# A four-layer network on one core: pairs of scan states added on VectorE, and layer 2's frequency stage rebuilt from column transforms and 32-row and 32-column matmuls

### What does this kernel compute?

```python
# layer 0
h = a_t * h + b_t                              # 16 states for each channel and point
y = einsum('bds,bs->bd', h, c_t)               # summed over the states
...
fused = einsum('bchw,oc->bohw', out_c, fuse_w) + fuse_b
x = x + (fused - mean) * rsqrt(var + EPS)      # instance norm
# layer 1
wt = relu(gamma * (x.mean((2, 3)) @ w1.T - rm) * rsqrt(rv + EPS) + beta) @ w2.T + b2
out = depthwise_conv3x3(x, wt, masked) + bias
# layer 2
xf = fft2(layernorm(x, n1_g, n1_b))
h = gelu(stack([xf.real, xf.imag], -1) @ fc1_w.T + fc1_b) @ fc2_w.T + fc2_b     # 2 -> 16 -> 2
x = x + ifft2(complex(h[..., 0], h[..., 1])).real
out = gelu(layernorm(x) @ mlp1_w.T + mlp1_b) @ mlp2_w.T + mlp2_b + x
# layer 3
y = gelu(window_product(layernorm(x), w_sed)) @ proj_w + proj_b
x = x + y
x = x + gelu(layernorm(x) @ fc1_w + fc1_b) @ fc2_w + fc2_b
```

### What was edited?

In `scan`, for `ADDED[n]` of the 24 steps of a piece in the loop (22, 24, 10, 24, 24 and 8 in the six slices), VectorE adds the two states' products and TensorE takes one matmul instead of two. In layer 2 a new stage `columns` makes the forward column transform with one matmul for each chunk, `frequencies` runs the network alone in four steps for a chunk (two for the last), each with three matmuls of 32 rows into three banks, one GELU over the three banks and three matmuls of 128 by 32 into three partition ranges of one bank, and then makes the inverse column transform with one matmul for each chunk. The biases of layer 2's first norm and of layer 3's projection become a row of ones under a matmul's operand instead of VectorE additions. The instance norm moves to the end of the block before; layer 2 and 3's units, the piece whose convolution TensorE takes, and the due times are cut anew.

```diff
+        def states_added(n):
+            dve.wait_ge(product, added.index(n) + 1)
+            nc.vector.tensor_tensor(k.hw[:, n % 3, 0, :], k.hw[:, n % 3, 0, :], k.hw[:, n % 3, 1, :],
+                                    ALU.add).then_inc(times_c, 1)
 
...
-            for sub in range(2):
+            for sub in range(1 if n in added else 2):
                 last = nc.tensor.matmul(piece.acc[m][:, 0:TT], k.t["ident"][:], k.hw[:, n % 3, sub, :],
-                                        start=p == 0 and sub == 0, stop=p == NS // 2 - 1 and sub == 1)
+                                        start=p == 0 and sub == 0, stop=p == NS // 2 - 1 and (sub == 1 or n in added))
...
+def instance_norm(k, ended, ready):
...
+        yield INSTANCE[0]
+        sp.wait_ge(ended.stored, 16)
+        after(sp, ready, "channels")
         sp.dma_start(fused, k.d["fused"]).then_inc(loaded, 16)
...
+def pooled_taps(k, b, ready):
...
-                dve.wait_ge(scaled, j + 1)
-                nc.vector.tensor_tensor(part, part, row(b, 6), ALU.add).then_inc(shifted, 1)
...
-                             k.xn[:, 2 * n:2 * n + 2, :].rearrange("p w c -> p (w c)"), start=True, stop=True).then_inc(mm, 1)
+                             k.bias_below_xn[:, 2 * n:2 * n + 2, :].rearrange("p w c -> p (w c)"), start=True, stop=True).then_inc(mm, 1)
...
+def columns(k, ready):
...
+    def tensor(pe):
+        for n, (c0, cols, _) in enumerate(CHUNKS):
+            yield n / 14
...
+            if n >= 4:
+                pe.wait_ge(moved, n - 3)
+            nc.tensor.matmul(k.P[0:96, n % 4, 0:cols], k.t["col_f"][:], k.Rb[:, c0:c0 + cols], start=True, stop=True).then_inc(mm, 1)
+
+    def scalar(act):
+        for n, (c0, cols, _) in enumerate(CHUNKS):
+            yield (n + 1) / 14
+            act.wait_ge(mm, n + 1)
+            nc.scalar.activation(k.spec[:, c0:c0 + cols], k.P[0:96, n % 4, 0:cols], ACT.Copy).then_inc(moved, 1)
...
+def frequencies(k, ready, first, end, since):
+    nc = k.nc
+    hid_mm, gel, acc_mm, got, inv_mm, moved, out = k.sems(7)
     chunks = CHUNKS[first:end]
-    steps = [(j, s, g) for j, (_, _, ns) in enumerate(chunks) for s in range(ns) for g in range(GRP)]
+    steps = [(j, s, g) for j, (_, _, ns) in enumerate(chunks) for s in range(ns) for g in range(2)]
     ends = {j: n for n, (j, _, _) in enumerate(steps)}
-    END = len(steps) + 1.0
-    NB = 4
+    END = len(steps) + .5 + .3 * len(chunks)
     before = dict(ready)
-    ready["summed"] = (got, len(chunks))
+    ready["summed"] = (moved, len(chunks))
     def tensor(pe):
         def hidden(n):
             j, s, g = steps[n]
             c0, cols, _ = chunks[j]
-            if n >= 3:
-                pe.wait_ge(gel, n - 2)
-            nc.tensor.matmul(k.P[:, n % 3, 0:cols], k.G[:, s, g * 128:g * 128 + 128], k.Rb[:, c0:c0 + cols],
-                             start=True, stop=True).then_inc(hid_mm, 1)
+            at = (2 * s + g) * 128
+            for t in range(TILES):
+                if n >= 1 and t == 0:
+                    pe.wait_ge(gel, n)
+                last = nc.tensor.matmul(k.P[:, t, 0:cols], k.W1[32 * t:32 * t + 32, at:at + 128], k.spec[32 * t:32 * t + 32, c0:c0 + cols],
+                                        start=True, stop=True)
+            last.then_inc(hid_mm, 1)
         yield 0
-        after(pe, before, "first_back")
+        after(pe, before, "columns")
         hidden(0)
-        hidden(1)
         for n, (j, s, g) in enumerate(steps):
             yield n / END
-            if n + 2 < len(steps):
-                hidden(n + 2)
+            if n + 1 < len(steps):
+                hidden(n + 1)
             cols, ns = chunks[j][1:]
             pe.wait_ge(gel, n + 1)
             if j >= 1 and s == 0 and g == 0:
                 pe.wait_ge(got, j)
-            nc.tensor.matmul(k.P[0:96, 3, 0:cols], k.V[:, s, g, :], k.fh[:, n % NB, 0:cols],
-                             start=(s == 0 and g == 0), stop=(s == ns - 1 and g == GRP - 1)).then_inc(acc_mm, 1)
-
-    last_step = {n: j for j, n in ends.items()}
+            for t in range(TILES):
+                last = nc.tensor.matmul(k.P[32 * t:32 * t + 32, 3, 0:cols], k.W2[:, 2 * s + g, :], k.fh[:, n % 2, t, 0:cols],
+                                        start=(s == 0 and g == 0), stop=(s == ns - 1 and g == 1))
+            last.then_inc(acc_mm, 1)
+        for n, (c0, cols, _) in enumerate(chunks):
+            yield (len(steps) + .3 * n) / END
+            pe.wait_ge(got, n + 1 if n < 3 else len(chunks))
+            if n >= 4:
+                pe.wait_ge(moved, n - 3)
+            nc.tensor.matmul(k.P[0:96, n % 4, 0:cols], k.t["col_i"][:], k.Rb[:, c0:c0 + cols], start=True, stop=True).then_inc(inv_mm, 1)
     def scalar(act):
-        def summed(j):
-            c0, cols, _ = chunks[j]
-            act.wait_ge(acc_mm, ends[j] + 1)
-            nc.scalar.activation(k.spec[:, c0:c0 + cols], k.P[0:96, 3, 0:cols], ACT.Copy).then_inc(got, 1)
-
         for n, (j, s, g) in enumerate(steps):
-            yield max(0, n - 1) / END
+            yield n / END
             cols = chunks[j][1]
             act.wait_ge(hid_mm, n + 1)
-            if n >= NB:
-                act.wait_ge(acc_mm, n - NB + 1)
-            nc.scalar.activation(k.fh[:, n % NB, 0:cols], k.P[:, n % 3, 0:cols], ACT.Gelu,
+            if n >= 2:
+                act.wait_ge(acc_mm, n - 1)
+            nc.scalar.activation(k.fh[:, n % 2, :, 0:cols], k.P[:, 0:TILES, 0:cols], ACT.Gelu,
                                  bias=k.t["fc1b"][:, 0:1]).then_inc(gel, 1)
-            if n - 2 in last_step:
-                summed(last_step[n - 2])
-        for j in range(len(chunks)):
-            if ends[j] + 2 >= len(steps):
-                summed(j)
+            if n >= 1 and ends[steps[n - 1][0]] == n - 1:
+                summed(act, steps[n - 1][0])
+        yield len(steps) / END
+        summed(act, len(chunks) - 1)
+        for n, (c0, cols, _) in enumerate(chunks):
+            yield (len(steps) + .3 * (n + 1)) / END
+            act.wait_ge(inv_mm, n + 1)
+            nc.scalar.activation(k.spec[:, c0:c0 + cols], k.P[0:96, n % 4, 0:cols], ACT.Copy).then_inc(moved, 1)
+    def summed(act, j):
+        c0, cols, _ = chunks[j]
+        act.wait_ge(acc_mm, ends[j] + 1)
+        nc.scalar.activation(k.Rb[:, c0:c0 + cols], k.P[0:96, 3, 0:cols], ACT.Copy).then_inc(got, 1)
...
-                last = nc.tensor.matmul(k.P[0:96, n % 4, 0:C], k.yg[:, kc, w, :], k.t["proj"][:, kc, :],
+                last = nc.tensor.matmul(k.P[0:96, n % 4, 0:C], yg[:, w, :] if kc == 0 else k.yg[:, 1, w, :],
+                                        k.t["proj"][:, 0, :] if kc == 0 else k.t["proj"][0:96, 1, :],
                                         start=kc == 0, stop=kc == 1)
...
-UNITS = (["norm_conv", "masked", "rows"] + ["freq"] * 13 + ["rows_inv", "norm_2"] + ["mlp"] * 6
+UNITS = (["pooled", "masked", "rows", "columns"] + ["freq"] * 13 + ["rows_inv", "norm_2"] + ["mlp"] * 6
          + ["norm_3", "transform", "products"] + ["correct"] * 16 + ["project", "norm_4"] + ["mlp_out"] * 6)
-CUTS = (0, 6, 13, 20, 27, 44, len(UNITS))
-SHARES = ((9.6, 24.8, 6.9, 34.6, 34.8, 0),
-          (0, 100, 0.2),
-          (1.3, 26.6, 20, 18.1, 36.8, 0),
-          (2.8, 48.3, 10.6, 15.4, 41.8, 0.9),
-          (2.1, 149.9, 19, 0),
-          (0, 14, 97.7, 2.8))
-LAG = (0.035, 0.003, 0.026, 0.04, 0.059, 0.006)
-BEND = (0.21, 0, 0.21, -0.32, -0.06, 0.37)
-SIDE = ((0, 45, 46.3, 6.5),
-        (0, 45, 48.2, 5),
-        (7.8, 55.4, 42.4, 5),
-        (12.4, 44.9, 50.8, 0),
-        (0, 45, 50, 2.5),
-        (3, 57.2, 60.3, 2.2))
-CONV_ON_PE = (0,)
+CUTS = (0, 7, 15, 22, 28, 45, len(UNITS))
+SHARES = ((10.7, 20, 14.2, 24.8, 10, 24.6, 0),
+          (0.8, 86.1, 4.1),
+          (1.3, 26.6, 21.2, 10.5, 36.8, 2.4),
+          (2.4, 48.3, 10.6, 13.5, 41.8, 2.3),
+          (0.1, 122.3, 47, 0),
+          (0, 14, 129.1, 4.7))
+LAG = (0.034, -0.006, 0.044, 0.043, 0.088, 0.008)
+BEND = (-0.02, -0.47, 0.19, -0.32, -0.26, 0.33)
+SIDE = ((2.3, 45, 44.2, 6.5),
+        (0, 50.5, 48.2, 4.9),
+        (4.1, 48.1, 41.2, 2.7),
+        (15.5, 44.9, 50.8, 0),
+        (1.2, 35.6, 50, 5.4),
+        (0, 48.2, 52, 4.6))
+ADDED = (22, 24, 10, 24, 24, 8)
+INSTANCE = (0.548, 0.692, 0.911)
+CONV_ON_PE = (3,)
...
-    k.together(*piece_streams(k, work, ps[0], ps[NT - 1], (ps[1], 1)))
+    k.together(*piece_streams(k, work, ps[0], ps[NT - 1], (ps[1], 1)), instance_norm(k, ps[NT - 1], {}))
...
+        if n == NT - 1 and scanned is not None:
+            pieces.append(instance_norm(k, ps[NT - 1], ready))
```

More of the change, by code:

```diff
@@ L38 @@
 KH = 25
-GRP = 6
+TILES = 3
 HID = 16
@@ L117, in dft_constants @@
         row_i[a * 48:a * 48 + 48, a * 48:a * 48 + 48] = inv
[L119 to L124, removed]
+    col = np.concatenate([np.stack([cos, -sin], 1), np.stack([sin, cos], 1)])
+    col = col.reshape(96, 2, 3, 16).transpose(0, 2, 1, 3).reshape(96, 96)
+    spread1 = np.zeros((3, 2, 16, 2, 2, 8))
```

(132 more changed lines are left out.)

142 lines of the change are left out of this document (60 added, 82 removed).

### Where does the old version spend its time?

The page is one execution under the profiler, slowest core; times in us unless marked ns, Lnnn a source line. Parts: engine busy times, 40 slices in busy tenths (PEclk is TensorE's granted clock), DMA queues, the critical chain, the costliest instruction groups (busy, mean ns, idle before and its releaser), DMA issues. The chain is left out here.

```text
span 9555.7 us, 85286 instructions
## 1 busy us (share of the span) xinstructions
PE 7845.0 (82%) x30314; PEld 4979.6 (52%) x30314; DVE 6736.8 (70%) x9698; ACT 4709.8 (49%) x7615; POOL 1029.4 (11%) x1262
## 2 busy tenths in 40 slices
PE   5666888888879798797987788788887979877979
PEld 3232445654457445563456544565445744565458
DVE  6999668766787757876688766876678775783131
ACT  2444664456544475355753466445654457532421
POOL 1222001110111100110011100101101110010000
PEclk7888998999989899898998899998988989988989
DMA  2222112122121212212112211212112121121010
GB/s 73 72 67 74 49 51 63 50 59 53 50 68 48 71 39 54 65 47 66 51 52 64 61 52 51 64 45 61 53 50 68 49 70 43 49 66 33 21 37 16
DMA packets 195346, 518.87 MB, mean 54 GB/s; under 512 B 16078, under 2 KB 75098, under 8 KB 189114
## 3 DMA queue, kind: packets, MB, share of 16 engines
q1 hardware_dynamic: 194906, 513.20, 19.7%
HBM read 435.28 MB, written 77.86 MB: 54 GB/s over the span
## 5 line engine op out<-in xcount | busy, mean ns | idle before, releaser
L753 PE MATMUL psum<-scan_work,ident 128*128 128x384 f32 x4608 | 1920.7, 544 | 550.1 <-DVE scan_work L705 549.6
L720 DVE TENSOR_TENSOR_SCAN scan_work<-decay,state,scan_work 128x384 f32<-128x384 f32 x2304 | 2208.1, 999 | 2.4
L745 POOL COPY state<-scan_work 128x2 f32<-128x2 f32 x1152 | 1003.7, 871 | 7302.9 <-DVE scan_work L720 7302.9
L700 DVE TENSOR_TENSOR scan_work<-delta_u,b_and_c 128x768 f32<-128x768 f32 x1152 | 1089.5, 946 | 814.4 <-PE psum L753 633.9
L753 PEld LDWEIGHTS psum<-scan_work,ident 128*128 128x128 f32 x4608 | 915.0, 209 | 1273.6 <-DVE scan_work L705 744.0
L661 ACT ACTIVATE decay<-delta,A 128x384 f32<-128x384 f32 x2304 | 1226.8, 603 | 686.5 <-DVE scan_work L720 445.4
L705 DVE TENSOR_TENSOR scan_work<-scan_work,b_and_c 128x768 f32<-128x768 f32 x1152 | 1098.3, 953 | 104.5 <-DMA arena<-in_x 71.1
L1344 PE MATMUL psum<-arena,fc_idft 128*96 128x368 f32 (+1 forms) x2400 | 962.7, 485 | 102.0 <-ACT arena L1361 84.7
L1329 PE MATMUL psum<-arena,dft_fc 96*128 96x368 f32 (+1 forms) x2400 | 979.4, 494 | 69.9 <-PEq L220 61.3
L1361 ACT ACTIVATE arena<-psum,fc1b 128x368 f32<-128x368 f32 (+1 forms) x1200 | 656.8, 567 | 617.7 <-PE psum L1329 602.4
L1598 PEld LDWEIGHTS psum<-arena 96*96 96x96 f32 x6016 | 757.8, 164 | 117.2 <-issue 94.2
(11 more groups left out here) (161 smaller groups left out, 8913.5 us busy)
## 6 DMA issues: line engine op xcount, KB each, us to landing
b_and_c<-bc_scratch SPq DMA_DIRECT2D x384, 768.0 KB, 5.2
arena<-w_hat_scratch SPq DMA_DIRECT2D x8, 2304.0 KB, 13.5
arena<-w_minus_scratch SPq DMA_DIRECT2D x40, 432.0 KB, 4.1
fused_scratch<-gates SPq DMA_DIRECT2D x48, 288.0 KB, 2.9
arena<-fused_scratch SPq DMA_DIRECT2D x8, 1728.0 KB, 15.6
arena<-in_x SPq DMA_DIRECT2D x8, 1728.0 KB, 21.2
spec_in_scratch<-arena SPq DMA_DIRECT2D x48, 288.0 KB, 3.5
arena<-spec_out_scratch SPq DMA_DIRECT2D x16, 864.0 KB, 10.1
```

What stands on the lines that cost most here:

```text
L700: nc.vector.tensor_tensor(k.hw[:, n % 3, :, :], piece.du[:, m, :].unsqueeze(1).to_broadcast([128, 2, TT]), k.bc[:, p % 2, 0, :, :], ALU.mu ...
L720: nc.vector.tensor_tensor_scan(k.hw[:, n % 3, sub, :], k.a[:, n % DEEP, sub, :], k.hw[:, n % 3, sub, :], k.state[:, at:at + 1], ALU.mult, ...
L745: nc.gpsimd.tensor_copy(k.state[:, m * NS + 2 * p:m * NS + 2 * p + 2], k.hw[:, n % 3, :, TT - 1]).then_inc(kept, 1)
L753: last = nc.tensor.matmul(piece.acc[m][:, 0:TT], k.t["ident"][:], k.hw[:, n % 3, sub, :], start=p == 0 and sub == 0, stop=p == NS // 2 - 1 ...
```

### How fast was the old version?

| what | before |
| --- | --- |
| time, median of three runs | 9562.0 us |
| the profiled execution's own time | 9557.61 us |
| span of its records | 9555.7 us |
| TensorE matmuls busy | 7845.0 us (82%) |
| VectorE busy | 6736.8 us (70%) |
| ScalarE busy | 4709.8 us (49%) |
| GpSimd busy | 1029.4 us (11%) |
| DMA | 518.87 MB, mean 54 GB/s |

### What happened to the run time?

The edit saved 5.8% of the run time.

The changed kernel took 9010.6 us (median of three runs, 9000.74 to 9010.97) against 9562.0 us: a ratio of 0.942 (95% interval 0.9399 to 0.9441), 551 us less.

The account below looks back on a forecast made before the run. The prediction took TensorE as the bound where the change acts most and VectorE in the MLP-to-products slice. About 120 us for each of seven images and 80 for the last gave 9562 - 840 - 80 = 8640 us, between 8430 and 8990.

Parts of the forecast that it names:

- this mechanism: In layer 2's frequencies: three matmuls on different partition ranges run side by side, leaving about 126 matmul times, some 100 us.
- 120 us for each of seven images: Gain per image: 35 to 40 us in three TensorE-bound slices, little in the VectorE-bound one, 10 to 15 in the others.
- TensorE's relief in the frequencies, 140 us an image: Layer 2's frequencies: 243 us an image of TensorE matmuls fall to some 100 us, about 140 us less.
- The added pairs, 93 us an image more: In the scan: 112 matmuls an image spared at 0.83 us, 93 us, for 55 to 60 us of VectorE additions.
- 35 to 40 us less in each of three slices, 10 to 15 in the others: Time saved per loop image in the three slices TensorE bounded, and in those neither TensorE-bound nor VectorE-bound.
- VectorE or ScalarE become the limit: Beside a scan, VectorE and ScalarE were to become the limit after the change; ScalarE staying near 85 us an image.
- Little in the slice that VectorE bounds: MLP-to-products slice, VectorE busy 171.45 of 190 us: additions about balanced by folded biases and moved convolution, so little gain.
- The last image, 80 us: Last image, nothing running beside its frequencies: 80 us less, with its instance norm moved ahead.
- not to 135: Last image's frequencies: steps of over 2 us, ending near 135 us instead of 198 us.
- The instance norm moved ahead: Named as part of the last image's 80 us gain, with no size of its own.

### Why was the prediction wrong in size, and right in direction?

The main cause of the 551 us is that three matmuls on separate partition ranges run side by side. With only that taken away, the three put on the same 32 rows or the same 32 output partitions, the kernel took 9618.9 us, 608 us more than with it and more than before the change. A group of three then took 2.12 us before the GELU and 2.04 us after it, against 0.89 and 0.82 us side by side, at the full clock. The prediction forecast a gain and took this mechanism as the likely one, and that held; its sum, 8640 us, was 371 us too low, and its range ended 21 us below the time.

The measured factor is 2.12 / 0.89 = 2.4 for the 32-row groups and 2.04 / 0.82 = 2.5 for the 32-column groups. The Trainium skill's page "TensorE: Matmul & The Clock Gate" gives 2.38 for three tiles of 32 columns, in its section "Why this matters for your kernels"; the trace's 2.5 is near it.

The step that failed is the one from TensorE's relief to time in the loop. The prediction took 140 us an image off TensorE in the frequencies and 93 us more through the added pairs, took TensorE for the limit of three slices, and came to 120 us for each of seven images. An image gained 65 us. The pairs gave nothing, because VectorE's additions took back what the spared matmuls gave, and the slices were not TensorE's throughout. (The prediction's own terms for an image, three slices of 35 to 40 us and 10 to 15 in the others, of which there are two, add up to 125 to 150 us and not to 120.)

Point by point:

- *TensorE's relief in the frequencies, 140 us an image.* It was 108 us: (979.4 + 962.7 - 488.6 - 412.0 - 94.0 - 80.6) / 8, the last two being the forward and inverse column transforms. A group took 1.22 and 1.03 us on average over the whole run, because part of the groups ran at the half clock, where a group measured 1.60 and 1.45 us.
- *The added pairs, 93 us an image more.* The prediction counted the spared matmuls in full and set VectorE's 55 to 60 us against other savings only in the slice that VectorE bounds; it gave them no price in the rest. With the pairs taken out the changed kernel took 9017.7 us against 9010.6, no difference that can be told; put alone into the kernel before, they made it 0.65% slower. With the additions left out but the matmuls still spared it took 8822.9 us: the spared matmuls gave 195 us for 348 us less TensorE time, and the additions took back 188 us for 360 us more VectorE time. The 348 us are 50 an image, about half of the 93, because the matmuls that stayed got slower: in the first slice the granted clock was 0.84 with two matmuls a step and 0.76 with one in most steps, and over the run a scan matmul went from 0.86 us to 0.97 (0.94 with the additions left out).
- *35 to 40 us less in each of three slices, 10 to 15 in the others.* The three slices that hold frequencies gained 15, 22 and 10 us; the fifth gained 7 and the sixth lost 4.5. (A chunk of frequencies went from the third to the second, and an MLP unit from the fourth to the third.) The prediction had read that TensorE was busy for 91% of one window beside a scan, and went from there to the end of three slices. In the first slice it was busy for 78% before the change. In the changed kernel's first slice VectorE and TensorE each fill stretches in turn, 14.83 of 15 us of VectorE here, 15.00 of 15 us of TensorE there, while over the whole slice VectorE is busy for 71% and TensorE for 74%. Nor did VectorE or ScalarE become the limit of the second slice: no engine is busy for more than 80% of it.
- *What a microsecond of an engine is worth.* The prediction has no such price; four comparisons give one. Sparing scan matmuls gave 195 us for 348 us of TensorE time, and the three matmuls one after another cost 608 us for 888 us of it. The additions cost 188 us for 360 us of VectorE time. With the frequencies' GELU replaced by a plain bias addition, the kernel was 179 us faster for 314 us of ScalarE time, nearly all of it table loads. That is between 0.5 and 0.7 on every one of these engines, with the waits that go with the work.
- *Little in the slice that VectorE bounds.* The fourth slice gained 15 us. Its busy VectorE time, 174 of 200 us before, was 174 of 185 us after it, since the additions (13 us) ate what the folded projection bias and the convolution moved to TensorE (5 us each) and an MLP unit moved to the third slice (3 us) had spared; without the additions it is a further 8.6 us shorter. So the 15 us are idle time of VectorE; which part of the new order took it out was not parted.
- *The last image, 80 us.* The part from the last piece's scan to the end, most of it the last image, gained 91 us: a sum without a second engine's work beside it came out nearly right. Its frequencies, with the column transforms, fell from 193 to about 150 us, not to 135; in part of that the granted clock was 0.50 and a step took 2.9 us instead of 2.2.
- *The instance norm moved ahead.* Put back, it costs 43 to 55 us over the whole run, 5 to 7 us an image.

How much the lower clock took by itself was not measured apart. The shares of the smaller parts, the folded biases, the moved convolution and the new due times, were not parted either, and no run cut the due times anew; whether the pairs gain something with due times of their own is open. With the three matmuls one after another, all that was left of the change, its new steps and its 400 GELU activations in place of 1200 included, made the kernel 65 us slower than before (9553.7 us on the same chip).

### What carries over to other kernels?

Before work is moved from one engine to another, price both sides by the stretches in which each engine is full, not by its mean: here 348 us of TensorE time spared for 360 us of VectorE time was worth nothing that could be measured, though TensorE was the busier engine by over 600 us (7284 against 6627 us without the pairs). The only slice in which it paid clearly, by 11.8 us, was the one in which TensorE was busy for 165 of 174 us without it; pairs in that slice alone were not run. Where two programs are merged and several engines take turns as the limit, a microsecond of busy time was worth 0.5 to 0.7 us in this kernel, and not a whole one. That is a start for an estimate elsewhere, and no run here shows that it holds in another kernel. Matmuls with few rows or few columns are worth placing on separate partition ranges: without it the rest of the change gained nothing.

### What did the runs show of the hardware that was not expected?

- In this kernel, relieving TensorE made its remaining matmuls slower. With 776 of the scan's matmuls left out and VectorE's work the same, the mean granted clock fell from 0.881 to 0.853 and a scan matmul went from 0.86 to 0.94 us, so that TensorE's busy time fell by 348 us and not by the 667 us that 776 matmuls of 0.86 us make. From the kernel before to the changed one the second slice's busy time fell from 163 of 179 us to 121 of 156 us and its granted clock from 0.99 to 0.82. Windows of the changed kernel show stretches at 0.50 (1.2 GHz) in which TensorE is busy throughout, and others at 1.00 (2.4 GHz).
- Switching ScalarE between the exponential of the scan and the GELU of the frequencies costs a table load of 1.283 us each way; with a plain bias addition in place of the frequencies' GELU, 211 of the 493 loads of the two largest groups went, and the kernel took 8831.5 us, 179 us less.
